# First edge pass of a two-layer graph network: VectorE makes masks before it scales updates, and three double buffers become rings of four

## The chip, the cores and the metric

The kernel runs on one core of one Trainium2 chip. The metric is device time in microseconds, the median of several runs, lower is better. Another, profiled execution gives the trace, in which times count from the start of the span.

## The reference, cut to what matters

50000 nodes and 50000 edges, 128 features, float32, edges sorted by destination. The first layer sends messages along edges, averages them per destination node and updates the nodes:

```python
msg_in = jnp.concatenate([x[src], x[dst]], axis=-1)
m = jax.nn.relu(msg_in @ W_msg + b_msg)
agg = segment_sum(m, dst, n) / maximum(cnt, 1.0)
h = jnp.concatenate([x, agg], axis=-1) @ W_upd + b_upd
h = where(h >= 0, h, prelu_a * h)
x = layernorm(x + batchnorm(h))
# then a second layer: attention over the same edges (GATv2), residual, layernorm
```

## The kernel before, in words

The kernel is a row of blocks that run one after the other: a set-up of index tables (to about 69 us in the trace), the first edge pass (to about 645 us), a node pass, and the passes of the second layer. Each pass works on 98 groups of 512 rows (`TILES` = 4 tiles of 128), and each engine has its own instruction stream, ordered by hand and coupled by semaphores. `need(engine, sem, value)` waits for a semaphore and drops out where the value is not positive.

The first edge pass takes a group of 512 edges through these steps (`g` is the group, `u` = g mod 2):

- SyncE, `load`: the DMA of one window of 640 consecutive node rows (`SPAN` = 5 tiles), which holds the destination rows of the group since edges are sorted, into `xw[u]` (L141), and the positions of the 512 destinations in the window, broadcast to all partitions, into `posb[u]` (L647). It waits for `turned[1][u]`, that is, for the products that last read this buffer.
- GpSimd: four indirect gathers of the source rows into `xe[u]` (L666), after the transposes have read the buffer (`turned[0][u]`) and its last gathers have landed. Then `gather_wide`: where a group's destinations don't fit the window, it waits for the window and gathers the destination rows into the first four tiles of `xw[u]` (L151), and waits for them. TensorE waits for the semaphore `whole` in every group. With these inputs the last group, which holds padding, takes that way.
- VectorE, `choose`: five 0/1 masks by comparison, `pick[u]` (L753), from positions.
- TensorE, `turn`: four transposes of the gathered rows into PSUM (L700). ScalarE copies them to `xT[0][u]` (L738).
- TensorE, `pick_rows`: six products, recorded as twelve matmuls, of window rows with masks, which give the destination rows transposed (L711). They wait for window, `whole`, masks, and the copy of two groups before. VectorE, `copy_x`, copies them to `xT[1][u]` (L760).
- TensorE, `messages`: two products with the two halves of `W_msg` (L719, L721); ScalarE applies bias and relu (L744).
- TensorE, `updates`: four products with the lower half of `W_upd` (L728).
- VectorE, `scale_updates`: a copy of destination numbers (L768) and the multiplication by one over the count (L769) into `mu[u]`. SyncE, `store`, writes it to `rows0` (L653).

`run_stages` unrolls the stages of one engine with their lags: at step s, stage `(f, lag)` handles group s - lag. A loop body holds four steps. The orders are

```python
run_stages(sp, [(load, 0), (store, 3)], EG)
run_stages(pe, [(messages, 1), (turn, 0), (pick_rows, 0), (updates, 1)], EG)
run_stages(act, [(relu, 1), (copy_x, 0)], EG)
run_stages(dve, [(copy_x, 1), (scale_updates, 2), (choose, 0)], EG)
```

GpSimd's groups are written out one by one. `run_ring` is the same for rings of `RING` = 4 buffers: a stage is called with the turn `n` and the buffer `b`, and the group is `n * RING + b`. The node pass that follows uses it.

Of the kernel before, what the change touches and what calls it, by code (L numbers as in the profile page):

```python
# [26 lines left out]
P = 128  # L27
D = 128
# [170 lines left out]
def build(nc, x, x_tiles, src_col, dst_col, dst_row, next_row, prev_row, tile_first, dst_tiles, ea_row,  # L199
# [33 lines left out]
    with top:  # L233
# [385 lines left out]


        with ExitStack() as ctx:
            xe = [sb(f"xe{u}", [P, TILES, D], F32, ctx) for u in range(2)]
            xw = [sb(f"xw{u}", [P, SPAN, D], F32, ctx) for u in range(2)]
            posb = [sb(f"posb{u}", [P, G], F16, ctx) for u in range(2)]
            pick = [sb(f"pick{u}", [P, BANDED], F32, ctx) for u in range(2)]
            xT = [[sb(f"xT{j}{u}", [P, G], F32, ctx) for u in range(2)] for j in range(2)]
            mT = [sb(f"mT{u}", [P, G], F32, ctx) for u in range(2)]
# [2 lines left out]
            ps_x = [[pb(f"ps_x{j}{u}", ctx=ctx) for u in range(2)] for j in range(2)]  # L630
            ps_m, ps_u = ([pb(f"{name}{u}", ctx=ctx) for u in range(2)] for name in ("ps_m", "ps_u"))

            pos_in, gathered, win_in = sem2("pos_in"), sem2("gathered"), sem2("win_in")
            wide_in, whole, pick_sb = sem("wide_in"), sem("whole"), sem("pick_sb")
            turned = [sem2(f"turned{j}_") for j in range(2)]
            xT_ready = [sem(f"xT_ready{j}") for j in range(2)]
            m_ps, m_sb, u_ps, u_sb = sem("m_ps"), sem("m_sb"), sem("u_ps"), sem("u_sb")
            stored = sem2("stored")
# [2 lines left out]

            @block.sync
            def _(sp):
                def load(i, u):
                    need(sp, turned[1][u], i, gate)
                    load_window(sp, i * 2 + u, u, x, xw, bases, win_in, D)
                    sp.dma_start(posb[u][:, :], positions[bass.ds(i * 2 + u, 1), :].rearrange("o q -> (o q)").partition_broadcast(P)  # L647
                                 ).then_inc(pos_in[u], 16)

                def store(i, u):  # L650
                    g = i * 2 + u
                    need(sp, u_sb, g + 1, gate)
                    sp.dma_start(in_order(rows0, g * G + E0, ROW0), mu[u][:, :, :]).then_inc(stored[u], 16)  # L653
                run_stages(sp, [(load, 0), (store, 3)], EG)
                for u in range(2):
                    sp.wait_ge(stored[u], 16 * EHALF)

            @block.gpsimd
            def _(pool):
                for g in range(EG):  # L660
                    u = g % 2
                    need(pool, turned[0][u], g // 2)
                    need(pool, gathered[u], (g // 2) * (16 * TILES))
                    for k in range(TILES):
                        t = g * TILES + k
                        pool.indirect_dma_start(  # L666
                            out=xe[u][:, k, :], out_offset=None, in_=x,
                            in_offset=bass.IndirectOffsetOnAxis(ap=srcc[:, t:t + 1], axis=0)).then_inc(gathered[u], 16)
                    gather_wide(pool, g, x, xw, dwide, wide, win_in, wide_in, whole)

                for u in range(2):
                    pool.wait_ge(stored[u], 16 * EHALF)
                any_wide = pool.value_load(folded[0:1, 0:1], min_val=0, max_val=1)
                with pool.If(any_wide):
                    with pool.Fori(0, GROUPS) as g:
                        pool.dma_start(rows0[bass.ds(g * G, G), :].rearrange("(k p) w -> p k w", p=P),
                                       blank0[:, :].unsqueeze(1).broadcast_to([P, TILES, ROW0])).then_inc(fold_clear, 16)
                    pool.wait_ge(fold_clear, 16 * GROUPS)
                    with pool.Fori(0, EG) as g:
                        pool.dma_start(one_row[:, :], dclip_t[bass.ds(g, 1), :]).then_inc(fold_row, 16)  # L680
                        need(pool, fold_row, g * 16 + 16, gate)
                        with pool.Fori(0, G) as e:
                            node = pool.value_load(one_row[0:1, bass.ds(e, 1)], min_val=0, max_val=NP - 1)
                            edge = g * G + E0 + e
                            pool.dma_start(rows0[bass.ds(node, 1), 0:D], rows0[bass.ds(edge, 1), 0:D], accum_op=ALU.add
                                           ).then_inc(fold_sum, 16)
                            pool.dma_start(rows0[bass.ds(node, 1), D:ROW0], rows0[bass.ds(edge, 1), D:ROW0]).then_inc(fold_sum, 16)
                            need(pool, fold_sum, e * 32 + 32, gate)
                        pool.inc_swdge_sem([fold_sum], [32 * G], mode="sub")
                    pool.sem_inc(gate, 1)  # L690
                pool.sem_inc(gate, 1)

            @block.tensor
            def _(pe):
                def turn(i, u):
                    g = i * 2 + u
                    pe.wait_ge(gathered[u], (i + 1) * (16 * TILES))
                    need(pe, xT_ready[0], g - 1)
                    for k in range(TILES):
                        last = nc.tensor.transpose(ps_x[0][u][:, k * P:(k + 1) * P], xe[u][:, k, :], ident[:, :])  # L700
                    last.then_inc(turned[0][u], 1)

                def pick_rows(i, u):
                    g = i * 2 + u
                    pe.wait_ge(win_in[u], (i + 1) * 16)
                    pe.wait_ge(whole, g + 1)
                    pe.wait_ge(pick_sb, g + 1)
                    need(pe, xT_ready[1], g - 1)
                    for n, (w, a, b) in enumerate(PIECES):
                        at = BAND0[w] - BANDS[w][0]  # L710
                        last = nc.tensor.matmul(ps_x[1][u][:, a:b], xw[u][:, w, :], pick[u][:, at + a:at + b],  # L711
                                                start=n == 0, stop=n == len(PIECES) - 1)
                    last.then_inc(turned[1][u], 1)

                def messages(i, u):
                    g = i * 2 + u
                    pe.wait_ge(xT_ready[0], g + 1)
                    need(pe, m_sb, g - 1)
                    nc.tensor.matmul(ps_m[u][:, :], wm[:, 0, :], xT[0][u][:, :], start=True, stop=False)  # L719
                    pe.wait_ge(xT_ready[1], g + 1)  # L720
                    nc.tensor.matmul(ps_m[u][:, :], wm[:, 1, :], xT[1][u][:, :], start=False, stop=True).then_inc(m_ps, 1)  # L721

                def updates(i, u):
                    g = i * 2 + u
                    pe.wait_ge(m_sb, g + 1)
                    need(pe, u_sb, g - 1)
                    for k in range(TILES):
                        last = nc.tensor.matmul(ps_u[u][:, k * D:(k + 1) * D], mT[u][:, k * P:(k + 1) * P], wu[:, 1, :],  # L728
                                                start=True, stop=True)
                    last.then_inc(u_ps, 1)  # L730
                run_stages(pe, [(messages, 1), (turn, 0), (pick_rows, 0), (updates, 1)], EG)

            @block.scalar
            def _(act):
                def copy_x(i, u):
                    act.wait_ge(turned[0][u], i + 1)
                    need(act, m_ps, i * 2 + u - 1)
                    nc.scalar.activation(xT[0][u][:, :], ps_x[0][u][:, :], ACT.Copy).then_inc(xT_ready[0], 1)  # L738

                def relu(i, u):  # L740
                    g = i * 2 + u
                    act.wait_ge(m_ps, g + 1)
                    need(act, u_ps, g - 1)
                    nc.scalar.activation(mT[u][:, :], ps_m[u][:, :], ACT.Relu, bias=bmsg).then_inc(m_sb, 1)  # L744
                run_stages(act, [(relu, 1), (copy_x, 0)], EG)

            @block.vector
            def _(dve):
                def choose(i, u):
                    dve.wait_ge(pos_in[u], (i + 1) * 16)  # L750
                    need(dve, turned[1][u], i)
                    for w in range(SPAN):
                        last = nc.vector.tensor_scalar(band(pick[u], w), posb[u][:, slice(*BANDS[w])], lane[:, w:w + 1], None,  # L753
                                                       ALU.is_equal)
                    last.then_inc(pick_sb, 1)

                def copy_x(i, u):
                    dve.wait_ge(turned[1][u], i + 1)
                    need(dve, m_ps, i * 2 + u - 1)
                    nc.vector.tensor_copy(xT[1][u][:, :], ps_x[1][u][:, :]).then_inc(xT_ready[1], 1)  # L760

                def scale_updates(i, u):

                    g = i * 2 + u
                    dve.wait_ge(u_ps, g + 1)
                    need(dve, stored[u], i * 16)
                    dve.sem_inc(gate, 1)
                    nc.vector.tensor_copy(mu[u][:, :, D:ROW0], dstf[:, bass.ds(g * TILES, TILES)].unsqueeze(2))  # L768
                    nc.vector.tensor_tensor(mu[u][:, :, 0:D], ps_u[u][:, :].rearrange("p (k d) -> p k d", k=TILES),  # L769
                                            share[:, bass.ds(g * TILES, TILES)].unsqueeze(2).broadcast_to([P, TILES, D]), ALU.mult  # L770
                                            ).then_inc(u_sb, 1)
                run_stages(dve, [(copy_x, 1), (scale_updates, 2), (choose, 0)], EG)


        with ExitStack() as ctx:
# [868 lines left out]
```

## Time and profile before

| | us |
|---|---|
| median of 3 runs | 2826.91 (2824.87 to 2828.87) |
| profiled execution, time | 2823.76 |
| its span | 2822.1 |
| TensorE (PE) busy | 2343.7 (83%) |
| VectorE (DVE) busy | 1724.7 (61%) |
| ScalarE (ACT) busy | 1195.8 (42%) |
| GpSimd (POOL) busy | 1680.0 (60%) |

Busy times are sums over the whole span. PEld is the loading of weights, which overlaps the matmuls of PE. Busy time of PE includes the modelled end of pipelined matmuls, so that starts tell more than ends. In a timeline a row begins with start and duration in us; what stands in brackets is the engine's idle time before it and what is taken to have ended it.

### The profile page before, as it was taken

What the parts mean: (1) busy time and instruction counts of PE and PEld (TensorE: products, weight loads), DVE (VectorE), ACT (ScalarE), POOL (GpSimd) and SP (SyncE); (2) the same over time, 40 slices, a digit from 0 to 9 for tenths busy, and PEclk for the clock granted to TensorE, in tenths of its full rate; (3) what the DMA queues carried; (4) which work ended last, traced back from release to release, by engine and by line L of the source; (5) the groups of instructions that cost most, each with busy time, mean ns of one, the idle gap of its engine ahead of it and who ended that gap; (6) DMA issues with size and microseconds to landing.
All of it is one profiled execution on the core that took longest, in us unless ns stands there. A gap on an engine that the chain in (4) does not pass through costs nothing. (4 is left out here: it accounts for less than half of the span.)

```text
span 2822.1 us, 66938 instructions
## 1 busy us (share of the span) xinstructions
PE 2343.7 (83%) x16497; PEld 1895.8 (67%) x16497; DVE 1724.7 (61%) x5268; ACT 1195.8 (42%) x2943; POOL 1680.0 (60%) x2314
## 2 busy tenths in 40 slices
PE   0899999987999889999998888888815777777776
PEld 0676666665777668777776776767605777777775
DVE  6445445445888866666665444444466777777775
ACT  0112212213555457777775111111103666666666
POOL 2666666660111177777775777777704666666665
PEclk9999999998999989999999999999957889999998
DMA  2666766666888667777776777777705555555552
GB/s 80 169 172 172 176 170 175 174 161 191 266 266 267 205 206 242 244 242 245 243 244 192 209 215 207 211 216 209 206 18 177 165 166 169 165 165 167 168 165 98
DMA packets 613698, 535.99 MB, mean 190 GB/s; under 512 B 46388, under 2 KB 491649, under 8 KB 613628
## 3 DMA queue, kind: packets, MB, share of 16 engines
q1 hardware_dynamic: 578524, 457.09, 54.2%
q0 software_dynamic: 33472, 78.11, 10.9%
q14 instruction: 52, 0.43, 0.1%
q8 instruction: 18, 0.29, 0.0%
q10 hardware_dynamic: 1632, 0.07, 0.0%
HBM read 343.24 MB, written 191.85 MB: 190 GB/s over the span
## 5 line engine op out<-in xcount | busy, mean ns | idle before, releaser
L666 POOL DMA_INDIRECT xe<-in_x,srcc x392 | 369.9, 944 | 217.9 <-issue 99.2
L1156 POOL DMA_INDIRECT gl<-xl,srct x392 | 380.2, 970 | 137.0 <-issue 104.3
L1478 PE MATMUL ps_n<-pay,pick 128*128 128x132 f32 x2156 | 305.4, 304 | 2.0 <-DVE pay L1559 1.2
L1478 PEld LDWEIGHTS ps_n<-pay,pick 128*128 128x128 f32 x2156 | 286.1, 213 | 4.5 <-issue 1.5
L744 ACT ACTIVATE mT<-ps_m,cols 128x512 f32<-128x512 f32 x98 | 67.3, 687 | 450.0 <-PE ps_m L721 450.0
L711 PE MATMUL ps_x<-pick,xw 128*128 128x180 f32 (+5 forms) x1176 | 220.5, 339 | 40.9 <-issue 35.4
L1495 PE MATMUL ps_o<-wout,el 128*128 128x128 f32 x784 | 126.3, 310 | 150.9 <-DVE el L1580 150.9
L711 PEld LDWEIGHTS ps_x<-pick,xw 128*128 128x128 f32 x1176 | 194.0, 193 | 77.0 <-issue 56.3
L962 POOL TENSOR_SCALAR x<-r,ty 128x128 f32<-128x128 f32 x392 | 215.2, 560 | 43.2 <-POOL ty L195 42.4
L807 POOL DMA_DIRECT2D h_t<-hT x98 | 54.1, 552 | 294.5 <-DVE hT L873 291.6
L1217 DVE TENSOR_SCALAR picka<-posba,lane 128x180 f32<-128x180 f16 (+4 forms) x490 | 140.7, 353 | 143.1 <-DMA posba<-positions 143.1
L829 PEld LDWEIGHTS ps_hn<-pickn,rw 128*128 128x128 f32 x980 | 172.7, 190 | 80.9 <-DVE pickn L865 63.3
L1495 PEld LDWEIGHTS ps_o<-wout,el 128*128 128x128 f32 x784 | 105.5, 209 | 170.4 <-DVE el L1580 135.0
L760 DVE COPY xT<-ps_x 128x512 f32<-128x512 f32 x98 | 67.8, 692 | 247.5 <-PE ps_x L711 247.5
L1175 PE MATMUL psa_z<-picka,xwa 128*128 128x180 f32 (+4 forms) x980 | 207.7, 362 | 4.7 <-issue 4.7
L1175 PEld LDWEIGHTS psa_z<-picka,xwa 128*128 128x128 f32 x980 | 183.0, 204 | 23.7 <-issue 5.5
L829 PE MATMUL ps_hn<-pickn,rw 128*128 128x180 f32 (+4 forms) x980 | 197.1, 348 | 0.4
L1201 ACT ACTIVATE ala<-psa_al 128x128 f32<-128x128 f32 x98 | 27.2, 278 | 387.7 <-DMA raw<-ala 381.0
L1170 PE MATMUL psa_z<-ident,gl 128*128 128x128 f32 x784 | 118.1, 296 | 68.2 <-DMA gl<-xl,srct 68.1
L1431 POOL TENSOR_TENSOR xls<-xln,coef 128x512 f32<-128x512 f32 x98 | 106.9, 1091 | 111.6 <-DVE coef L1566 100.7
L1225 DVE SCALAR_TENSOR_TENSOR zT<-zb 128x512 f32<-128x512 f32 x98 | 68.1, 695 | 158.5 <-ACT zb L1207 156.0
L1170 PEld LDWEIGHTS psa_z<-ident,gl 128*128 128x128 f32 x784 | 98.6, 197 | 94.7 <-DMA gl<-xl,srct 88.8
(282 smaller groups left out, 5800.1 us busy)
## 6 DMA issues: line engine op xcount, KB each, us to landing
xn<-in_x_tiles SPq DMA_DIRECT2D x196, 256.0 KB, 3.1
xwa<-xr SPq DMA_DIRECT2D x98, 330.0 KB
rw<-rows SPq DMA_DIRECT2D x98, 322.5 KB, 3.7
xw<-in_x SPq DMA_DIRECT2D x98, 320.0 KB, 3.5
rwn<-rows SPq DMA_DIRECT2D x98, 320.0 KB, 3.2
xr<-xro SPq DMA_DIRECT2D x98, 264.0 KB, 3.5
rows<-mu SPq DMA_DIRECT2D x98, 258.0 KB
h_t<-hT POOLq DMA_DIRECT2D x98, 256.0 KB, 3.0
```

Source lines behind the costliest of these rows:

```text
L666: pool.indirect_dma_start(out=xe[u][:, k, :], out_offset=None, in_=x, in_offset=bass.IndirectOffsetOnAxis(ap=srcc[:, t:t + 1], axis=0)).th ...
L711: last = nc.tensor.matmul(ps_x[1][u][:, a:b], xw[u][:, w, :], pick[u][:, at + a:at + b], start=n == 0, stop=n == len(PIECES) - 1)
L829: last = nc.tensor.matmul(ps_h[u][:, slice(*BANDS[w])], rw[b][:, w, 0:D], band(pick[u], w), start=False, stop=w == SPAN - 1)
L962: last = nc.gpsimd.tensor_scalar(x1[u][:, k, :], r[u][:, k, :], tiny[u][:, 0, k:k + 1], tiny[u][:, 1, k:k + 1], ALU.mult, ALU.add)
L1156: pool.indirect_dma_start(out=gl[b][:, k, :], out_offset=None, in_=xl_t, in_offset=bass.IndirectOffsetOnAxis(ap=srct[:, t:t + 1], axis=0)) ...
L1170: nc.tensor.matmul(ps_z[u][:, k * P:(k + 1) * P], gl[b][:, k, :], ident[:, :], start=False, stop=False)
L1175: last = nc.tensor.matmul(ps_z[u][:, slice(*BANDS[w])], xw[b][:, w, 0:D], band(pick[b], w), start=False, stop=w == SPAN - 1)
L1217: last = nc.vector.tensor_scalar(band(pick[b], w), posb[b][:, slice(*BANDS[w])], lane[:, w:w + 1], None, ALU.is_equal)
L1225: nc.vector.scalar_tensor_tensor(zT[u][:, :], zb[u][:, :], SLOPE, zb[u][:, :], ALU.mult, ALU.max).then_inc(z_sb, 1)
L1431: nc.gpsimd.tensor_tensor(heads(xls[u][:, :, :]), heads(xl[b][:, :, :]), coef[u][:, :, :].unsqueeze(3).broadcast_to([P, TILES, HEADS, C]), ...
L1478: last = nc.tensor.matmul(ps_n[u][:, t // 2, (t % 2) * ROWR:(t % 2 + 1) * ROWR], pick[u][:, at:at + P], pay[u][:, w, :], start=first, stop ...
L1495: last = nc.tensor.matmul(ps_o[:, k * D:(k + 1) * D], el[u][:, k * P:(k + 1) * P], wout[:, :], start=True, stop=True)
```

## The change

Three double buffers of the first edge pass (`xe`, `xw`, `posb`) become rings of four, with the semaphores of their DMAs. `turned[0]` and `turned[1]` become one counter each instead of one for each buffer, and a buffer is refilled when the group four before it has been read. All stages get `(n, b)` instead of `(i, u)`. The other buffers (`pick`, `xT`, `mT`, `mu`, and PSUM) stay double. The lag of `store` goes from 3 to 4. VectorE's order becomes copy, masks, scaling. The orders of TensorE and ScalarE stay.

```diff
-            xe = [sb(f"xe{u}", [P, TILES, D], F32, ctx) for u in range(2)]
-            xw = [sb(f"xw{u}", [P, SPAN, D], F32, ctx) for u in range(2)]
-            posb = [sb(f"posb{u}", [P, G], F16, ctx) for u in range(2)]
+            xe = [sb(f"xe{b}", [P, TILES, D], F32, ctx) for b in range(RING)]
+            xw = [sb(f"xw{b}", [P, SPAN, D], F32, ctx) for b in range(RING)]
+            posb = [sb(f"posb{b}", [P, G], F16, ctx) for b in range(RING)]
...
-            pos_in, gathered, win_in = sem2("pos_in"), sem2("gathered"), sem2("win_in")
+            pos_in, gathered, win_in = sem2("pos_in", RING), sem2("gathered", RING), sem2("win_in", RING)
...
-            turned = [sem2(f"turned{j}_") for j in range(2)]
+            turned = [sem(f"turned{j}") for j in range(2)]
...
-                def load(i, u):
-                    need(sp, turned[1][u], i, gate)
-                    load_window(sp, i * 2 + u, u, x, xw, bases, win_in, D)
+                def load(n, b):
+                    g = n * RING + b
+                    need(sp, turned[1], g - (RING - 1), gate)
+                    load_window(sp, g, b, x, xw, bases, win_in, D)
...
-                run_stages(sp, [(load, 0), (store, 3)], EG)
+                run_ring(sp, [(load, 0), (store, 4)], EG)
...
-                    need(pool, turned[0][u], g // 2)
-                    need(pool, gathered[u], (g // 2) * (16 * TILES))
+                    b, n = g % RING, g // RING
+                    need(pool, turned[0], g - (RING - 1))
+                    need(pool, gathered[b], n * (16 * TILES))
...
-                run_stages(pe, [(messages, 1), (turn, 0), (pick_rows, 0), (updates, 1)], EG)
+                run_ring(pe, [(messages, 1), (turn, 0), (pick_rows, 0), (updates, 1)], EG)
...
-                    dve.wait_ge(pos_in[u], (i + 1) * 16)
-                    need(dve, turned[1][u], i)
+                    dve.wait_ge(pos_in[b], (n + 1) * 16)
+                    need(dve, turned[1], g - 1)
...
-                run_stages(dve, [(copy_x, 1), (scale_updates, 2), (choose, 0)], EG)
+                run_ring(dve, [(copy_x, 1), (choose, 0), (scale_updates, 2)], EG)
```

## Rows read from the trace of the kernel before

**Rows 1.** Stretches: length, busy time of each engine, PEclk, DMA share, GB/s.
```profile
85.00:635.00 550.00, 509.06 (x2681) 377.79 (x2680) 270.37 (x768) 112.81 (x192) 361.93 (x384) 1.00 0.68 172
660.00:1000.00 340.00, 319.37 (x1576) 237.48 (x1574) 273.91 (x815) 174.71 (x297) 55.98 (x103) 0.97 0.80 249
```
**Rows 2.** Groups, 200 to 600 us (70 groups of edges): busy, mean ns | idle before.
```profile
L666 POOL DMA_INDIRECT xe<-in_x,srcc x281 | 265.2, 944 | 135.9 <-issue 72.7 <-PE ps_x L700 63.2
L711 PE MATMUL ps_x<-pick,xw 128*128 128x180 f32 (+5 forms) x840 | 155.1, 335 | 27.4 <-issue 27.4
...
L700 PE MATMUL ps_x<-ident,xe 128*128 128x128 f32 x280 | 42.0, 273 | 0.0
```
**Rows 3.** Timeline of one group: start, duration, work [idle before].
```profile
305.12 0.94 POOL L666 DMA_INDIRECT xe<-in_x,srcc  x1 [0.97 <-PE ps_x L700]
...
305.29 2.22 PE L711 MATMUL ps_x<-pick,xw 128*128 128x180 f32 x12 [0.44 <-issue]
...
307.34 1.11 PE L728 MATMUL ps_u<-wu,mT 128*128 128x128 f32 x8
...
307.64 0.69 DVE L760 COPY xT<-ps_x 128x512 f32<-128x512 f32 x1 [2.46 <-PE ps_x L711]
...
308.73 0.17 DVE L768 COPY mu<-dstf 128x4 f32 x1 [0.40 <-PE ps_u L728]
...
309.45 1.39 DVE L753 TENSOR_SCALAR pick<-posb,lane 128x180 f32<-128x180 f16 x5
...
310.00 0.60 PE L700 MATMUL ps_x<-ident,xe 128*128 128x128 f32 x4
...
310.94 2.21 PE L711 MATMUL ps_x<-pick,xw 128*128 128x180 f32 x12 [0.34 <-issue]
```
**Rows 4.** Timeline, start of the pass, TensorE and VectorE.
```profile
81.67 1.44 DVE L753 TENSOR_SCALAR pick<-posb,lane 128x180 f32<-128x180 f16 x5
...
82.77 0.60 PE L700 MATMUL ps_x<-ident,xe 128*128 128x128 f32 x4
...
83.25 2.21 PE L711 MATMUL ps_x<-pick,xw 128*128 128x180 f32 x12
...
87.97 0.60 PE L700 MATMUL ps_x<-ident,xe 128*128 128x128 f32 x4
...
88.88 2.22 PE L711 MATMUL ps_x<-pick,xw 128*128 128x180 f32 x12 [0.31 <-DVE pick L753]
```
**Rows 5.** Timeline and line 666: the gathers, and what runs beside them.
```profile
L666 POOL DMA_INDIRECT xe<-in_x,srcc x392: 938/944/1031, 69.6 to 623.0; - x196
...
69.58 1.00 POOL L666 DMA_INDIRECT xe<-in_x,srcc  x1 [33.42 <-POOLq L288]
...
76.57 1.12 PE L700 MATMUL ps_x<-ident,xe 128*128 128x128 f32 x4 [16.59 <-DMA xe<-in_x,srcc]
...
87.13 0.94 POOL L666 DMA_INDIRECT xe<-in_x,srcc  x1 [0.30 <-issue]
...
87.25 1.37 DVE L753 TENSOR_SCALAR pick<-posb,lane 128x180 f32<-128x180 f16 x5
...
88.38 0.94 POOL L666 DMA_INDIRECT xe<-in_x,srcc  x1 [0.30 <-issue]
...
228.58 0.94 POOL L666 DMA_INDIRECT xe<-in_x,srcc  x1 [2.42 <-issue]
```
**Rows 6.** Timeline, the last group of the pass.
```profile
629.84 0.60 PE L700 MATMUL ps_x<-ident,xe 128*128 128x128 f32 x4
...
630.10 0.94 POOL L151 DMA_INDIRECT xw<-in_x,dwide  x1 [0.30 <-issue]
...
634.77 4.25 PE L711 MATMUL ps_x<-pick,xw 128*128 128x180 f32 x12 [4.33 <-POOLq L155]
...
638.82 1.73 PE L728 MATMUL ps_u<-wu,mT 128*128 128x128 f32 x8
```
**Rows 7.** DMA issues, 200 to 600 us: size, time to landing.
```profile
xw<-in_x SPq DMA_DIRECT2D x71, 320.0 KB, 3.5
```

More of the change, by code:

```diff
@@ L643, in _, with store @@
             def _(sp):
-                def load(i, u):
-                    need(sp, turned[1][u], i, gate)
-                    load_window(sp, i * 2 + u, u, x, xw, bases, win_in, D)
[L647 to L651, printed above, removed]
+                def load(n, b):
+                    g = n * RING + b
+                    need(sp, turned[1], g - (RING - 1), gate)
+                    load_window(sp, g, b, x, xw, bases, win_in, D)
+                    sp.dma_start(posb[b][:, :], positions[bass.ds(g, 1), :].rearrange("o q -> (o q)").partition_broadcast(P)
+                                 ).then_inc(pos_in[b], 16)
+                def store(n, b):
+                    g, u = n * RING + b, b % 2
                     need(sp, u_sb, g + 1, gate)
                     sp.dma_start(in_order(rows0, g * G + E0, ROW0), mu[u][:, :, :]).then_inc(stored[u], 16)
-                run_stages(sp, [(load, 0), (store, 3)], EG)
+                run_ring(sp, [(load, 0), (store, 4)], EG)
                 for u in range(2):
@@ L660, in _ @@
                 for g in range(EG):
-                    u = g % 2
-                    need(pool, turned[0][u], g // 2)
-                    need(pool, gathered[u], (g // 2) * (16 * TILES))
+                    b, n = g % RING, g // RING
+                    need(pool, turned[0], g - (RING - 1))
+                    need(pool, gathered[b], n * (16 * TILES))
                     for k in range(TILES):
@@ L666, in _ @@
                         pool.indirect_dma_start(
-                            out=xe[u][:, k, :], out_offset=None, in_=x,
-                            in_offset=bass.IndirectOffsetOnAxis(ap=srcc[:, t:t + 1], axis=0)).then_inc(gathered[u], 16)
+                            out=xe[b][:, k, :], out_offset=None, in_=x,
+                            in_offset=bass.IndirectOffsetOnAxis(ap=srcc[:, t:t + 1], axis=0)).then_inc(gathered[b], 16)
                     gather_wide(pool, g, x, xw, dwide, wide, win_in, wide_in, whole)
@@ L694, in _, with turn, pick_rows @@
             def _(pe):
-                def turn(i, u):
-                    g = i * 2 + u
-                    pe.wait_ge(gathered[u], (i + 1) * (16 * TILES))
+                def turn(n, b):
+                    g, u = n * RING + b, b % 2
+                    pe.wait_ge(gathered[b], (n + 1) * (16 * TILES))
                     need(pe, xT_ready[0], g - 1)
                     for k in range(TILES):
[L700 to L705, printed above, removed]
+                        last = nc.tensor.transpose(ps_x[0][u][:, k * P:(k + 1) * P], xe[b][:, k, :], ident[:, :])
+                    last.then_inc(turned[0], 1)
+                def pick_rows(n, b):
+                    g, u = n * RING + b, b % 2
+                    pe.wait_ge(win_in[b], (n + 1) * 16)
                     pe.wait_ge(whole, g + 1)
@@ L708, in pick_rows, with messages @@
                     need(pe, xT_ready[1], g - 1)
-                    for n, (w, a, b) in enumerate(PIECES):
+                    for j, (w, a, c) in enumerate(PIECES):
                         at = BAND0[w] - BANDS[w][0]
[L711 to L716, printed above, removed]
+                        last = nc.tensor.matmul(ps_x[1][u][:, a:c], xw[b][:, w, :], pick[u][:, at + a:at + c],
+                                                start=j == 0, stop=j == len(PIECES) - 1)
+                    last.then_inc(turned[1], 1)
+                def messages(n, b):
+                    g, u = n * RING + b, b % 2
                     pe.wait_ge(xT_ready[0], g + 1)
@@ L721, in messages, with updates @@
                     nc.tensor.matmul(ps_m[u][:, :], wm[:, 1, :], xT[1][u][:, :], start=False, stop=True).then_inc(m_ps, 1)
-                def updates(i, u):
-                    g = i * 2 + u
+                def updates(n, b):
+                    g, u = n * RING + b, b % 2
                     pe.wait_ge(m_sb, g + 1)
@@ L730, in updates, with copy_x, relu @@
                     last.then_inc(u_ps, 1)
-                run_stages(pe, [(messages, 1), (turn, 0), (pick_rows, 0), (updates, 1)], EG)
+                run_ring(pe, [(messages, 1), (turn, 0), (pick_rows, 0), (updates, 1)], EG)
             @block.scalar
             def _(act):
-                def copy_x(i, u):
-                    act.wait_ge(turned[0][u], i + 1)
-                    need(act, m_ps, i * 2 + u - 1)
+                def copy_x(n, b):
+                    g, u = n * RING + b, b % 2
+                    act.wait_ge(turned[0], g + 1)
+                    need(act, m_ps, g - 1)
                     nc.scalar.activation(xT[0][u][:, :], ps_x[0][u][:, :], ACT.Copy).then_inc(xT_ready[0], 1)
-                def relu(i, u):
-                    g = i * 2 + u
+                def relu(n, b):
+                    g, u = n * RING + b, b % 2
                     act.wait_ge(m_ps, g + 1)
@@ L744, in relu, with choose, copy_x, scale_updates @@
                     nc.scalar.activation(mT[u][:, :], ps_m[u][:, :], ACT.Relu, bias=bmsg).then_inc(m_sb, 1)
-                run_stages(act, [(relu, 1), (copy_x, 0)], EG)
+                run_ring(act, [(relu, 1), (copy_x, 0)], EG)
             @block.vector
             def _(dve):
-                def choose(i, u):
-                    dve.wait_ge(pos_in[u], (i + 1) * 16)
-                    need(dve, turned[1][u], i)
+                def choose(n, b):
+                    g, u = n * RING + b, b % 2
+                    dve.wait_ge(pos_in[b], (n + 1) * 16)
+                    need(dve, turned[1], g - 1)
                     for w in range(SPAN):
-                        last = nc.vector.tensor_scalar(band(pick[u], w), posb[u][:, slice(*BANDS[w])], lane[:, w:w + 1], None,
+                        last = nc.vector.tensor_scalar(band(pick[u], w), posb[b][:, slice(*BANDS[w])], lane[:, w:w + 1], None,
                                                        ALU.is_equal)
                     last.then_inc(pick_sb, 1)
-                def copy_x(i, u):
-                    dve.wait_ge(turned[1][u], i + 1)
-                    need(dve, m_ps, i * 2 + u - 1)
+                def copy_x(n, b):
+                    g, u = n * RING + b, b % 2
+                    dve.wait_ge(turned[1], g + 1)
+                    need(dve, m_ps, g - 1)
                     nc.vector.tensor_copy(xT[1][u][:, :], ps_x[1][u][:, :]).then_inc(xT_ready[1], 1)
-                def scale_updates(i, u):
-                    g = i * 2 + u
+                def scale_updates(n, b):
+                    g, u = n * RING + b, b % 2
                     dve.wait_ge(u_ps, g + 1)
-                    need(dve, stored[u], i * 16)
+                    need(dve, stored[u], (n * 2 + b // 2) * 16)
                     dve.sem_inc(gate, 1)
```

## The prediction

> **What bounds the kernel now.** The page gives each engine's share over the whole span, and that says little here, because the span is a row of passes with different limits. The change touches one of them, so the first view is busy time by stretch. From 85 to 635 us, nearly all of the first edge pass, TensorE is busy 509.06 of 550 us at full clock, VectorE 270, GpSimd 362, and the DMA engines 68% at 172 GB/s [rows 1]. TensorE is the fullest, and it is not full. Groups of instructions say where its idle time lies: all of it ahead of line 711, the six products that pick the destination rows, 27.4 us over 70 groups; GpSimd's gathers have far more idle time [rows 2].
>
> The timeline of one group shows what the 0.39 us is. From the first product of one group (305.29) to that of the next (310.94) is 5.65 us. VectorE copies when the products end (307.64), stands until the updates have drained (307.34 + 1.11 = 308.45, its next instruction starts at 308.73), scales, and begins the masks of the next group only at 309.45. They end at 310.84, and the next products start at 310.94, 0.10 us behind, while the transposes started at 310.00 have long been issued [rows 3]. So one circle holds the pass: products, updates, scaling, masks, products. The row calls the releaser "issue", so I lean on the times, and on the start of the pass, where the same wait is put down to the masks by name (88.88) [rows 4].
>
> Masks don't depend on updates. They stand behind them only by VectorE's written order (copy, scale, masks).
>
> **The change, part by part.**
>
> *Masks ahead of scaling.* The number of instructions stays. New circle for the masks: copy at 307.64, 0.69 us, then 1.39 to 1.44 us of masks, done by 309.8 instead of 310.84. What TensorE needs: everything else it does for a group (products, updates, the two message products, up to the first transpose) takes 310.00 - 305.29 = 4.71 us, and four transposes are issued in less than the 0.60 us they last. One of them has a mean of 273 ns, so the starts lie (0.60 - 0.273)/3 = 0.11 us apart and the engine is free after 4 x 0.11 = 0.44 us [rows 2, 3]. That is a period of 4.71 + 0.44 = 5.15 us. The trace has one period in which the masks were there in time: masks done at 83.11, transposes 82.77, products 83.25, next transposes 87.97, so 5.20 us [rows 4]. Both ends count, and I take 5.18. The masks would then be ready at 309.8 where TensorE wants them at about 310.44: 0.6 us of cover. If that cover were gone, each 0.1 us missed would cost 0.1 us x 96.
>
> Between the transposes of group 1 (82.77) and of group 97 (629.84) lie 96 periods, 547.07 us, 5.70 each [rows 4, 6]. At 5.18 they take 497.3: **49.8 us less**. At 5.22 it would be 46.0, at 5.15 it would be 52.7.
>
> What the scaling loses: it begins after the masks, at about 309.8, with 0.17 + 0.7 us, done near 310.7 instead of 309.5. Waiting for it are the store on the SyncE queue and, two groups later, the updates that reuse its PSUM bank; both have most of two periods. VectorE's next copy is due at 307.64 + 5.18 = 312.8. Cost 0.
>
> *Four buffers for gathered rows.* GpSimd issues four gathers a group at a pitch of 1.25 us (87.13, 88.38), 5.0 us a group, and now waits 0.97 us at the first of them for the transposes of two groups before (305.12) [rows 3, 5]. In the old kernel that wait hides 0.7 us a group; at 5.18 it is nearly gone whatever the ring, so GpSimd becomes the second bound, 0.18 us below the first. Once in 28 groups it also has a gap of 2.42 us where 0.30 is usual (228.58, the longest of three alike), 2.1/28 = 0.08 us a group. 5.08 is still under 5.18, and a ring of four lets it run ahead over such a gap. With two buffers part of those gaps would show. Value 0, bounds: -1 us if all is as above, +10 us if landings lag (5.28 a group).
>
> *Four buffers for window rows and positions.* The window lands 3.5 us after issue; it is issued after the products of two groups before and used some 9 us later [rows 7]. Nothing waits for it now, except once.
>
> *The last group.* It is a wide one: when its window is there GpSimd issues four more gathers (the last at 630.10), and TensorE's products start at 634.77, although the transposes were issued from 629.84. With the mask wait alone they would start 0.44 us behind: **4.5 us lost**. After that stand the products take 4.25 us instead of 2.22 and the updates 1.73 instead of 1.11; from start to start, (638.82 - 634.77) - (307.34 - 305.29) = 2.0 us, and 1.73 - 1.11 = 0.6 in the updates, **2.6 us lost** [rows 3, 6]. With the ring the window of group 97 is asked for when the products of group 93 are through, and GpSimd is far enough ahead (start of its gathers 69.58 + 97 x 5.0 + 3 x 2.1 = 561; with its four gathers done 566, four wide ones 571, landed 575 by the 3.7 us that pass between 631.04 and 634.77 now). TensorE's transposes of group 97 come at 82.77 + 497.3 = 580. All 7.1 us go; if GpSimd lags by 5 us or more, they come back one for one.
>
> *The start.* SyncE now issues four windows and position rows at once (448 KB each) instead of two, beside the first gathers. TensorE's first transposes wait for the first gather (16.59 us of idle, 76.57) [rows 5]. A landing later by 1 us moves all. Bounds 0 and 2; I take **+1.0 us**.
>
> *Other.* One semaphore for both buffers instead of two, same number of waits. The passes after are not touched; their bounds are their own, and the stretch between the last scaling and their first work (store, barrier) remain. Cost 0.
>
> **Sum**, from the profiled execution (span 2822.1, time 2823.76): -49.8 - 7.1 + 1.0 = -55.9 us, so 2767.9. The median of the three timed runs is 2826.91, 3.15 above that execution, so the median of the changed kernel comes to **2771 us**.
>
> **A rule that speaks against it.** The rows first: 392 gathers take 938 to 1031 ns, and in the stretch where GpSimd waits for nobody two gathers at 87.13 and 88.38 keep duration and pitch while masks run from 87.25 to 88.62 [rows 5]. The Trainium skill, page "SBUF — State Buffer", section "Who interferes with whom", says that a VectorE instruction in a two-port mode shuts GpSimd out of the port pair for its whole length, descriptor writing for DMAs included, and counts tensor_scalar among the kinds that can. By that rule the result would be the slow rival below. The trace speaks against it for these masks.
>
> **Rivals.**
>
> 1. *GpSimd becomes the bound.* For: only 0.1 us a group is left between 5.08 and 5.18, and the DMA engines get denser (68% x 5.70/5.18 = 75%), so gathers can land later. Against: a pass right after this one runs the DMA engines at 80% and 249 GB/s [rows 1], and a late landing costs once, a slow pitch every group. If the pitch went to 1.32 (5.28 a group), the steady part gains 40 and the rest stays: about 2781.
> 2. *The wait isn't the masks* but TensorE's own queue, as "issue" would have it. Then only the last group gains, 7 us: 2820. Against: 0.10 us between masks and products, again and again, and 88.88.
> 3. *The slow side: masks hold the gathers.* Now most of the masks (309.45 to 310.84) fall into GpSimd's own wait (it sits from 304.15 to 305.12, and so in each group). With the ring GpSimd never pauses, so all of them fall on gathers. If each mask stopped a gather for its length, a group would cost 5.0 + 1.4 = 6.4 us, 0.7 more than now, and 96 x 0.7 = 67 us: 2894 (2826.9 + 67), less the 7 of the last group, 2887. It decides as soon as the gathers' pitch passes 5.70/4 = 1.43 us. Against: the two gathers at 87.13 and 88.38.
> 4. *More than forecast:* 5.15 a group and no loss at the start, 4 us below the forecast: 2767, inside its own range.
>
> **How the numbers follow.** Forecast with its own range (5.15 to 5.22 a group, start 0 to 2, the last group 3 to 7): 0.84, 2765 to 2780. Rival 1: 0.08. Rival 2: 0.04. Rival 3: 0.03. Something outside these, above or below: 0.01. Since stretches at half clock in later passes can shift with the time at which they begin, I widen by 3 us below, and above I take in most of rival 1: 2762 to 2787. A change within 0.2% (5.7 us) is about what can't be told from none. Faster by more than that: forecast, rival 1 and most of rival 2, 0.95. Within: 0.02. Slower: 0.03.
>
> **What would show it.** The period of line 711 at 5.15 to 5.20, no idle time ahead of it, VectorE in order copy, masks, scaling, with its wait for the updates gone. GpSimd: pitch 1.25, its wait for line 700 gone for most of the pass. The last products start 0.44 us behind their transposes, at 2.2 us length. The pass is over near 590 instead of 645 us, and everything later is moved by as much. The prediction is wrong if the gathers' pitch is above 1.3 us, if line 711 still waits, now for DMA or GpSimd, or if a later pass gives time back.

## The result, and the profile after

The changed kernel takes 2761.54 us (median of 4 runs, 2759.82 to 2764.43) where the kernel before takes 2826.59: ratio 0.977, interval 0.9753 to 0.9787, 65 us less. The profiled executions differ by a little less, 2823.76 against 2760.81, and their spans by 62.8 us (2822.1 against 2759.3). A second series of the same kernel gave 2763.77 against 2825.75, ratio 0.9781 (0.9768 to 0.9795), 62 us less. So two series of one kernel differ by some 3 us in what they save, and differences of that size between the kernels below are read from traces, not from times.

I had said 2771, and no lower than 2762. Direction and mechanism were right; the size of the main term was too small, and the first series lies half a microsecond below the range. The second lies inside it.

The first view is again busy time by stretch, in the steady part of the pass, beside the first row of [rows 1]. The columns are the stretch and its length, then busy time of PE, PEld, DVE, ACT and POOL with their counts, PEclk, DMA share and GB/s.

```profile
85.00:575.00 490.00, 488.93 (x2694) 377.15 (x2694) 253.36 (x768) 113.50 (x194) 363.23 (x384) 1.00 0.77 192
```

TensorE is busy 99.8% of the time instead of 92.6%, at an unchanged full clock, and the DMA engines carry 192 instead of 172 GB/s. Groups of instructions from 100 to 570 us, beside [rows 2]:

```profile
L667 POOL DMA_INDIRECT xe<-in_x,srcc x368 | 348.5, 947 | 112.2 <-issue 108.5 <-DMA xe<-in_x,srcc 2.1 <-PE ps_x L701 1.5
L712 PE MATMUL ps_x<-pick,xw 128*128 128x180 f32 (+1 forms) x1116 | 199.3, 329 | 0.0
```

The products have no idle time ahead of them any more, and GpSimd's wait for the transposes is nearly gone (1.5 us in 92 groups). The timeline of one group, to be laid beside [rows 3]:

```profile
303.08 0.60 PE L701 MATMUL ps_x<-ident,xe 128*128 128x128 f32 x4
303.41 2.11 PEld L712 LDWEIGHTS ps_x<-pick,xw 128*128 128x128 f32 x12
303.52 2.14 PE L712 MATMUL ps_x<-pick,xw 128*128 128x180 f32 x12
...
305.50 1.11 PE L729 MATMUL ps_u<-wu,mT 128*128 128x128 f32 x8
305.70 0.69 DVE L764 COPY xT<-ps_x 128x512 f32<-128x512 f32 x1 [2.31 <-PE ps_x L712]
...
306.31 1.40 DVE L756 TENSOR_SCALAR pick<-posb,lane 128x180 f32<-128x180 f16 x5
...
307.63 0.16 DVE L771 COPY mu<-dstf 128x4 f32 x1
307.70 0.68 DVE L772 TENSOR_TENSOR mu<-ps_u,share 128x512 f32<-128x512 f32 x1
308.17 0.60 PE L701 MATMUL ps_x<-ident,xe 128*128 128x128 f32 x4
...
308.60 2.14 PE L712 MATMUL ps_x<-pick,xw 128*128 128x180 f32 x12
```

VectorE goes copy, masks, scaling with no idle time between them; the masks end at 307.71, and the products that use them start at 308.60. From transposes to transposes it is 5.09 us here, 5.083 over the 96 periods (84.49 to 572.46).

And the last group and the end of the pass, beside [rows 6]:

```profile
564.45 0.94 POOL L151 DMA_INDIRECT xw<-in_x,dwide  x1 [4.47 <-DMA xw<-in_x]
...
572.46 0.60 PE L701 MATMUL ps_x<-ident,xe 128*128 128x128 f32 x4
...
574.12 2.22 PE L712 MATMUL ps_x<-pick,xw 128*128 128x180 f32 x12 [1.07 <-issue]
```

Most of the gain lies in this pass. GpSimd releases the next block at 592.7 where it did so at 654.1; of the span's 62.8 us, 61.4 are there by then, and 1.4 come in the later blocks together, which is within what they differ between profiled runs (from there to the end 2166.6 and 2169.3 us in two profiles of this same kernel).

### The profile page after: what moved, and what is told of

The parts are those of the page before. It is cut to its first block and busy times, and to the rows that moved or that the text cites. A ratio compares the mean times of both kernels' runs of the same rounds, so it can differ in the third digit from the quotient of the medians.

```text
span 2759.3 us, 66829 instructions
## 1 busy us (share of the span) xinstructions
PE 2314.8 (84%) x16497; PEld 1885.3 (68%) x16497; DVE 1707.7 (62%) x5268; ACT 1194.9 (43%) x2943; POOL 1682.9 (61%) x2314
## 5 line engine op out<-in xcount | busy, mean ns | idle before, releaser
L712 PE MATMUL ps_x<-pick,xw 128*128 128x180 f32 (+5 forms) x1176 | 211.7, 331 | 1.1 <-issue 1.1
L1434 POOL TENSOR_TENSOR xls<-xln,coef 128x512 f32<-128x512 f32 x98 | 106.7, 1089 | 110.6 <-DVE coef L1569 99.8
```

Source lines behind the costliest of these rows:

```text
L712: last = nc.tensor.matmul(ps_x[1][u][:, a:c], xw[b][:, w, :], pick[u][:, at + a:at + c], start=j == 0, stop=j == len(PIECES) - 1)
L1434: nc.gpsimd.tensor_tensor(heads(xls[u][:, :, :]), heads(xl[b][:, :, :]), coef[u][:, :, :].unsqueeze(3).broadcast_to([P, TILES, HEADS, C]), ...
```

## The experiments

Two things were changed at once, so the first set takes them apart: order alone, rings alone, and the rings in two steps.

**Order alone.** The kernel before, with this:

```diff
-                run_stages(dve, [(copy_x, 1), (scale_updates, 2), (choose, 0)], EG)
+                run_stages(dve, [(copy_x, 1), (choose, 0), (scale_updates, 2)], EG)
```

> The kernel before with one line changed: VectorE's order is copy, masks, scaling; all buffers stay double. Theory A (the order carries the steady gain, and the period fell below my 5.15 to 5.20 because a product that doesn't wait has its weights loaded ahead): period 5.08 us, line 711 from first product to updates 1.98 instead of 2.05 us. The last group costs its 6 us again, the start is as before (1.7 us better than in the changed kernel), GpSimd's drain at the end of the pass is 5.0 instead of 6.9 us (2.0 better), late gathers (the three 2.4 us gaps) cost 0 to 3 us: 2761.5 + 6 - 1.7 - 2.0 + 0 to 3 = 2764 to 2767. Rival B (two gather buffers can't feed a period of 5.1 us, the rings carry a part): period 5.2 or more, 2775 or more.

Measured: 2768.76 us (2768.14 to 2775.52), ratio 0.9795 (0.9781 to 0.9808), 58 us below the kernel before. Theory A holds: most groups take 5.08 us, products to updates 1.98. The mean period is 5.12, because GpSimd's three long gaps now show. The timeline around the last of them has first GpSimd's gap, then TensorE waiting for gathered rows:

```profile
501.82 0.95 POOL L666 DMA_INDIRECT xe<-in_x,srcc  x1 [3.46 <-issue]
...
508.05 0.65 PE L700 MATMUL ps_x<-ident,xe 128*128 128x128 f32 x4 [1.50 <-DMA xe<-in_x,srcc]
...
580.00 4.25 PE L711 MATMUL ps_x<-pick,xw 128*128 128x180 f32 x12 [4.77 <-POOLq L155]
```

The last row is the last group, which waits as it did before the change. The time is 1.8 us above the top of what A allowed. In the trace the gaps cost 3.8 us (96 periods take 491.7 us for 488.0 in the changed kernel) where I gave them 3 at most, and the last group 6.5 where I gave it 6.

**Rings alone.** The changed kernel, with this:

```diff
-                run_ring(dve, [(copy_x, 1), (choose, 0), (scale_updates, 2)], EG)
+                run_ring(dve, [(copy_x, 1), (scale_updates, 2), (choose, 0)], EG)
```

> The changed kernel with VectorE's old order (copy, scaling, masks); the rings stay. Theory A: period 5.70, products to updates 2.05 us; the last group saves 6, the start costs 1.7, the drain 2.0: 2826.6 - 2.3 = 2824 (2821 to 2826). Rival B: the rings, by other addresses of the buffers or earlier data, give the 0.07 us in the products: 1.98 and a period of 5.63, 2817. Rival C (my rival 2, the wait is TensorE's queue and not the masks): 2765.

Measured: 2821.53 us (2818.84 to 2824.81), ratio 0.9982 (0.9973 to 0.9991), 5 us below the kernel before. Period 5.70, and TensorE's timeline shows products at 2.05 and the wait back:

```profile
301.77 2.22 PE L712 MATMUL ps_x<-pick,xw 128*128 128x180 f32 x12 [0.33 <-issue]
303.82 1.11 PE L729 MATMUL ps_u<-wu,mT 128*128 128x128 f32 x8
```

So the length of the products goes with the wait and not with the buffers. The rings alone save only in the last group (here the products start 0.82 us behind their transposes, before the change 4.93), less what they cost at the start and in the drain: at the release of the next block the trace is 2.9 us ahead of the kernel before. The other 2 us of the 5 lie behind the pass or in the noise. Rival C, my own rival 2, is dead: with the new order on the same rings the wait is gone, with the old order it is there.

**The ring for gathered rows, in two steps.** First, in the changed kernel, two buffers and two semaphores for gathered rows, the rest as it is:

```diff
-            xe = [sb(f"xe{b}", [P, TILES, D], F32, ctx) for b in range(RING)]
+            xe = [sb(f"xe{u}", [P, TILES, D], F32, ctx) for u in range(2)]
...
-            pos_in, gathered, win_in = sem2("pos_in", RING), sem2("gathered", RING), sem2("win_in", RING)
+            pos_in, gathered, win_in = sem2("pos_in", RING), sem2("gathered"), sem2("win_in", RING)
...
-                    need(pool, turned[0], g - (RING - 1))
-                    need(pool, gathered[b], n * (16 * TILES))
+                    need(pool, turned[0], g - 1)
+                    need(pool, gathered[b % 2], (g // 2) * (16 * TILES))
...
-                    pe.wait_ge(gathered[b], (n + 1) * (16 * TILES))
+                    pe.wait_ge(gathered[u], (n * 2 + b // 2 + 1) * (16 * TILES))
```

The gathers and the transposes go to `xe[b % 2]` and `xe[u]` with it.

> The changed kernel with the gathered rows back in two buffers with two semaphores; window rows and positions keep four. Theory A (the ring for gathered rows gives nothing, and GpSimd's drain at the end of the pass costs about 1 us for each semaphore its DMAs use): period 5.08, drain 5.0, 2759.5 to 2762 (the upper end if the 2.4 us gaps of GpSimd come back and show). Rival B: the ring for gathered rows hides late gathers: period above 5.1, 2765 or more.

Then two buffers, but four semaphores as in the changed kernel:

> As e3_xe2 (two buffers for gathered rows), but their DMAs keep four semaphores. If the drain goes by semaphores it is 6.9 us and the time 2 us above e3_xe2. If it goes by buffers or by gathers in flight it is 5.0 and the two kernels are equal.

Measured: 2768.47 (2766.89 to 2771.51) and 2767.23 us (2764.48 to 2768.52). The first lies above what theory A allowed, where rival B put it. The second was to be 2 us above the first and came out 1.2 below, with intervals that overlap. The waits from 100 to 560 us, of the first kernel, then of the second, say why:

```profile
POOL xe L667 <- issue: 89.8, 277, 2.1
PEld ps_x L701 <- issue: 49.6, 172, 2.0
```

```profile
POOL xe L667 <- issue: 86.1, 280, 0.5
PEld ps_x L701 <- issue: 47.7, 181, 0.3
```

The last number is the longest wait. With two semaphores the gaps are there and the mean period is 5.12; with four they are gone and it is 5.08, on the same two buffers. So in the steady part the semaphores help and the two extra buffers don't, and rival B had the number but not the reason. Both kernels lose in the last group: the products start 3.35 and 3.28 us behind their transposes, 1.66 in the changed kernel, since GpSimd can't run ahead. The drain is what I had supposed. GpSimd's instruction at the end of the pass, in the first kernel and in the second (duration three times, in ns):

```profile
L621 POOLq DRAIN  x1: 4961/4961/4961, 592.7 to 592.7; - x1
```

```profile
L621 POOLq DRAIN  x1: 6921/6921/6921, 588.6 to 588.6; - x1
```

Two semaphores more, 1.96 us more. So the ring of four with its four semaphores costs 2 us there, and gives more than that back: the first kernel releases the next block 5.0 us after the changed one, the second 2.8 us (1.2 of them were lost at its start, 1.6 in the last group).

**The store's lag.** In the changed kernel:

```diff
-                run_ring(sp, [(load, 0), (store, 4)], EG)
+                run_ring(sp, [(load, 0), (store, 5)], EG)
```

> The changed kernel with the lag of the store 5 instead of 4, so that SyncE asks for the window of a group before it waits for the scaling that the next store needs. Theory: the last, wide group starts late because its window is asked for 4 us late behind a store (issued at 558.8 though the products of group 93 ended at 554.7). With lag 5 it is asked for at about 555, the stand ahead of the last products (1.67 us from the transposes) falls to 0.44, 1.2 us gained: 2760.3. Rival: GpSimd's own gathers set the start of the wide ones (they end at 560.0), then it falls only in part or not.

Measured: 2761.07 us (2759.74 to 2768.86), ratio 0.9777 (0.9764 to 0.979). In the timeline the theory holds to the letter: GpSimd's first wide gather comes at once behind its gathers of source rows, and the products are on time.

```profile
559.97 0.95 POOL L151 DMA_INDIRECT xw<-in_x,dwide  x1 [0.30 <-issue]
...
572.25 0.60 PE L701 MATMUL ps_x<-ident,xe 128*128 128x128 f32 x4
...
572.69 2.14 PE L712 MATMUL ps_x<-pick,xw 128*128 128x180 f32 x12
```

The 1.2 us are less than the time can tell from the changed kernel.

**The start.** In the changed kernel:

```diff
                 def load(n, b):
                     g = n * RING + b
+                    if isinstance(g, int) and 2 <= g < RING:
+                        sp.wait_ge(turned[0], g - 1)
                     need(sp, turned[1], g - (RING - 1), gate)
```

> The changed kernel, in which SyncE holds the windows of groups 2 and 3 until the transposes of groups 0 and 1 are done. Theory: the four windows at once delay the first gathers, the transposes of group 1 come at 82.8 instead of 84.5, and the pass ends 1.7 us earlier: 2759.8. Rival: by then GpSimd's pitch (5.0 a group, against 5.08) is the bound, and a part of it is lost again as waits for gathers: 2761.

Measured: 2762.94 us (2761.76 to 2764.55), no gain. The transposes of group 1 come at 83.84, not 82.8 and not 84.49. That is earlier than in every other kernel with rings, but these lie between 84.26 and 85.74 though all of them ask for four windows at once, so how much of the lost 1.7 us is due to the four windows is known only roughly. The rest is open: up to the first transposes SyncE and GpSimd issue here what they issued in the kernel before, and still these start at 77.33, where they started at 76.57.

**Masks made twice.** In the changed kernel, after the five masks (`DOUBLED` is 5, so all are made again):

```diff
+            spare = [sb(f"spare{u}", [P, BANDED], F32, ctx) for u in range(2)]
...
+                    for w in range(SPAN - DOUBLED, SPAN):
+                        last = nc.vector.tensor_scalar(band(spare[u], w), posb[b][:, slice(*BANDS[w])], lane[:, w:w + 1], None,
+                                                       ALU.is_equal)
                     last.then_inc(pick_sb, 1)
```

> The changed kernel, in which VectorE makes the five masks a second time, into a spare tile, before it reports them; 1.4 us more on the path to the products. Theory (the masks are the next thing in line, with 0.6 us of cover): products wait again, from one product start to the next 2.35 to the copy + 0.6 + 2.8 + 0.1 = 5.85 us, products to updates back at 2.05: 2761.5 + 96 x 0.77 = 2835. Rival (masks never held the products, TensorE's queue does): 5.08 and 2761.

Measured: 2820.84 us (2816.28 to 2828.31), period 5.71. The wait is back, and with it the longer products:

```profile
302.26 1.34 DVE L761 TENSOR_SCALAR spare<-posb,lane 128x180 f32<-128x180 f16 x5
...
303.71 2.22 PE L714 MATMUL ps_x<-pick,xw 128*128 128x180 f32 x12 [0.44 <-issue]
```

The spare masks end at 303.60 and the products start 0.11 us later, as with the masks of [rows 3]. This shows from the other side that masks hold products. The size was less than I said, 0.63 us a group and not 0.77. In the period shown my sum of 5.85 is met (copy 300.20, next copy 306.05), but others are shorter, 5.46 to 5.77 among twenty from group 20 on. The masks themselves differ: in the single records of the trace a period is 5.46 us where the ten masks take 0.11 us more than at their shortest, and 5.77 where they take 0.59 more. The same mask, made for use and made again, 200 to 560 us:

```profile
L758 DVE TENSOR_SCALAR pick<-posb,lane 128x104 f32<-128x104 f16 x63 | 27.2, 431 | 0.0
L761 DVE TENSOR_SCALAR spare<-posb,lane 128x104 f32<-128x104 f16 x63 | 16.5, 262 | 0.0
```

The long ones are mostly those that start some 0.5 to 0.65 us after a gather of GpSimd has started (see "The rule on ports" below).

**One semaphore less on the branch not taken.** In the changed kernel `fold_clear` is replaced by `fold_row`.

> The changed kernel with one semaphore less among those of GpSimd's DMAs: the branch for folded groups, which isn't taken with these inputs, uses the semaphore of its rows for its clearing as well. If the drain at the end of the pass goes by all semaphores that the program could use it falls from 6.92 to 5.9 us; if by those that were used it stays at 6.92.

Measured: drain 6.92 us (2762.25 us in one run). The drain did not fall, so only semaphores whose DMAs were issued seem to count; this is one case.

**Fewer semaphores on the full ring.** In the changed kernel, the four gather buffers with two semaphores, as in the first step above, and the store's lag of 5.

> The changed kernel with two semaphores instead of four for its ring of four gather buffers (a gather is issued only when the one before it on the same semaphore has landed), and with the store's lag of 5. Theory: the drain at the end of the pass falls from 6.92 to 4.96 us, the stand in the last group goes (1.67 to 0.44 us), and if the 2.4 us gaps of GpSimd come back with two semaphores, the ring hides most of them: 2761.5 - 2.0 - 1.2 + 0 to 2 = 2758.3 to 2760.3, the fastest so far. Rival: gaps of 3 x 2.1 us eat up the 0.075 us a group by which GpSimd is ahead, the period rises to 5.12 as with two buffers: 2762 or more.

> The changed kernel once more, on the same chip and in the same rounds, for comparison: 2761.5 (2759 to 2764), period 5.08, drain 6.92, no gap of GpSimd over 0.3 us.

Measured on one chip: 2766.75 us (2762.33 to 2772.27) and, for the changed kernel, 2763.77 (2760.75 to 2766.54). The theory's 2758.3 to 2760.3 is missed and the rival's "2762 or more" holds, though the period is 5.098 and not its 5.12. The drain is 4.96 us, but the gaps are back, and the ring doesn't hide them all; the likely reason is that GpSimd is hardly faster than TensorE (5.0 against 5.08 us a group). The intervals of the two kernels overlap; what follows is from the traces:

```profile
PEld ps_x L701 <- issue: 43.0, 153, 1.1
PEld ps_x L701 <- DMA xe<-in_x,srcc: 6.1, 17, 0.7
```

```profile
PEld ps_x L701 <- issue: 47.4, 180, 0.3
```

These are TensorE's waits ahead of the transposes from 100 to 560 us, in this kernel and in the changed one. The last group waits as before the change (products 4.94 us behind their transposes, 4.22 us long), since GpSimd comes to it late (its last gather of source rows ends at 570.25, in the changed kernel at 559.97). No version tried is clearly faster than the changed kernel; the one with the store's lag of 5 is level with it.

## Why the prediction was right or wrong

**Right: the wait and what removes it.** The circle of products, updates, scaling and masks held the pass. Order alone gives 58 of the 65 us, rings alone 5, and both together 2 more than the sum of the two, which is less than two series of one kernel differ. That the row's "issue" was the masks is shown by the twice-made masks and by the rings with the old order.

**Wrong: the steady term.** The step that failed is "Both ends count, and I take 5.18". It gave 49.8 us; measured is 547.07 - 487.97 = 59.1, a period of 5.083. Both ends of that step were too long, for one main reason. The 4.71 us of TensorE's other work, taken from [rows 3], had the products in it at 2.05 us, the length they have when they have just waited. The row of 5.20 in [rows 4] was not, as I had read it, a period in which the masks were there in time. Its masks end at 83.11 and the weight load of the products follows 0.11 us later, as after a wait:

```profile
83.22 2.11 PEld L711 LDWEIGHTS ps_x<-pick,xw 128*128 128x128 f32 x12
```

So it has the long products too (83.25 to 85.31), and a start of the products at 0.48 instead of 0.44. Products that find their masks ready take 1.98. Groups by shape, 200 to 560 us, before and after, show where the 0.07 us lie:

```profile
L711 PE MATMUL ps_x<-pick,xw 128*128 128x252 f32 x126 | 42.3, 418 | 0.0
...
L711 PE MATMUL ps_x<-pick,xw 128*128 128x180 f32 x126 | 34.2, 354 | 24.7 <-issue 24.7
...
L711 PE MATMUL ps_x<-pick,xw 128*128 128x216 f32 x126 | 33.3, 346 | 0.0
```

```profile
L712 PE MATMUL ps_x<-pick,xw 128*128 128x252 f32 x142 | 47.7, 418 | 0.0
...
L712 PE MATMUL ps_x<-pick,xw 128*128 128x216 f32 x142 | 37.5, 346 | 0.0
L712 PE MATMUL ps_x<-pick,xw 128*128 128x180 f32 x142 | 33.4, 317 | 0.0
```

Of the shapes shown only the first product of a group (128x180) changes, from 354 to 317 ns on the mean, and it is recorded as two matmuls: 2 x 0.037 = 0.07 us. In single records all of it lies in the first of the two, 391 against 318 ns; the second has 316 in both kernels. So the right sum was 4.71 - 0.07 + 0.44 = 5.08, and 96 x 0.10 us is the 9.3 us that were missing. It was 1.98 with and without rings (changed kernel, order alone) and 2.05 with and without rings (rings alone, kernel before). It need not be the masks that are waited for: in the last group of the changed kernel, which waits for its wide rows, products to updates is 2.06 (574.12, 576.18), and with the store's lag of 5, where it doesn't wait, 1.98 (572.69, 574.67). The likely cause is in the timeline after: the weight load of the first product starts at 303.41, under the transposes, and its matmul 0.11 us later at 303.52. In the kernel before both had to wait for the masks, and the matmul starts 0.04 us behind its load (305.29):

```profile
305.25 2.11 PEld L711 LDWEIGHTS ps_x<-pick,xw 128*128 128x128 f32 x12 [0.64 <-issue]
```

The Trainium skill, page "TensorE: Matmul & The Clock Gate", section "Step-by-step: what each phase is for", says that TensorE pulls weight loads ahead of matmuls in flight; the trace after agrees, with the load at 303.41 under transposes that last to 303.68. That the load is the whole of the 0.07 us is argued, not shown.

**The start:** cost 1.0 forecast, 1.7 measured (transposes of group 1 at 84.49 for 82.77); holding two of the four windows back gave some of it back, the rest is open.

**The last group:** -7.1 forecast, -5.9 measured (from its transposes to the end of the last scaling 15.3 us before, 9.4 after). The lengths were as said (products 2.22, updates 1.11). What the prediction didn't name is why they had been longer: after 4.33 us of idle time TensorE was granted half its clock in these products before the change, and after 1.07 us full clock (the same stretches, before and after):

```profile
634.80:639.00 4.20, 4.20 (x13) 3.69 (x14) 0.00 (x0) 0.00 (x0) 0.00 (x0) 0.50 0.00 0
574.10:576.30 2.20, 2.18 (x13) 2.04 (x14) 0.00 (x0) 0.00 (x0) 0.00 (x0) 1.00 0.17 48
```

What failed is "the window of group 97 is asked for when the products of group 93 are through": SyncE's queue has a store ahead of it that waits for a scaling, so it was asked for 4 us later; a lag of 5 takes that away.

**Not foreseen: GpSimd's drain.** "Cost 0" for the stretch between the last scaling and the next pass was wrong by 1.96 us, for two more semaphores.

**The ring for gathered rows, "value 0":** right for the steady period as long as no gap comes, wrong in the last group and for the gaps. I had counted three gaps of 2.1 us as going on, hidden by the ring (and had called the one of 2.42 us the longest, where it is the shortest of 2.42, 2.47 and 2.59). They vanished, with the semaphores and not with the ring.

**The sum again:** -59.1 + 1.7 - 5.9 + 1.96 = -61.3 us, with the 61.4 us found at the next pass's start. The rest of the difference to the median's 65 is the later blocks (1.4) and the 2 us by which the profiled pair lies closer together than the medians. So the steady term was off by 9.3 us, and the start, the last group and the drain, all off the other way, hid 3.9 of it. The forecast for the pass was 5.4 us short (-55.9 for -61.3), which by itself would have given 2765.6, inside the range; the other 4 us of the miss are the later blocks and the distance from the profiled time to the median, which I took as 3.15 us and which is 0.7 in the changed kernel.

**The rule on ports,** my rival 3, did not hold the gathers: 368 of them at 947 ns beside masks, 944 before. It is the masks that get longer. In the records of the changed kernel a mask that starts 0.5 to 0.65 us after a gather of 0.94 us has started takes 0.11 to 0.18 us more than usual on the mean, and one that starts elsewhere less than 0.05 more; copies and scalings out of PSUM don't change. In the kernel before, the first mask of a row mostly stood there (128x180: 430 ns on the mean of 200 to 560 us, 319 after), inside the circle. TensorE doesn't wait for masks any more, so in the changed kernel this costs no time; in the kernel with masks made twice it did. What holds the masks is not shown. Rival 1 was nearer than its 0.08 of chance suggests: GpSimd's four gathers take 5.0 us, TensorE's group 5.08.

## What to carry to other kernels

When a wait is taken away, price what remains from instructions that didn't wait: one that had to wait can be longer itself, and its length in the old profile is then part of the stall. Look at an engine's written order before adding buffers; here one line moved gave nine tenths of the gain. And a ring costs where it isn't looked for, at the start, at the end of the block, and in the queue order of the loads that feed it.

## What the runs showed of the hardware

- The end-of-block drain on GpSimd took 4.96 us where its DMAs had signalled three semaphores (in four kernels) and 6.92 us where they had signalled five (in seven), 0.98 us more for each.
- GpSimd's gathers stop for an extra 1.8 to 3.3 us behind the 113th, 225th and 337th gather of the pass, in all four kernels that signal them on two semaphores, whether with two buffers or four. In none of the seven kernels with four semaphores do they stop there. What stops them is open.
- A group of products that had to wait took 2.05 us from its first start to the next work, one that hadn't 1.98; the 0.07 us lie in the first matmul of the group (391 against 318 ns).
- A mask (VectorE, float16 in, float32 out) that started 0.5 to 0.65 us after a gather on GpSimd took 0.1 to 0.2 us longer, up to 0.55 for 0.305 us at 128x180, while the gathers kept to 0.94 to 0.96 us on the mean.
